# A two-layer graph attention kernel: 105 edge slices without overlap, with carried maxima and sums, in place of 108 that overlap

### What does this kernel compute?

```python
def gat_conv(x, src, dst, W, att_src, att_dst, bias, n_nodes):
    h = (x @ W).reshape(n_nodes, 4, 64)
    a_src = (h * att_src).sum(-1)
    a_dst = (h * att_dst).sum(-1)
    alpha = leaky_relu(a_src[src] + a_dst[dst])
    m = segment_max(alpha, dst)
    e = exp(alpha - m[dst])
    denom = segment_sum(e, dst)
    w = e / clip(denom, 1e-16)[dst]
    return segment_sum(w[:, :, None] * h[src], dst).reshape(n_nodes, 256) + bias

# 12500 nodes, 212500 edges sorted by dst, every node with a loop to itself;
# gat_conv adds a second loop
x = x + gat_conv(relu(gat_conv(layernorm(x), ...)), ...)   # two layers
x = x + ffn(layernorm(x))    # 8 experts, the 2 that the router picks
```

### Which lines change?

The list is cut into 105 slices of 1,920 entries, all of them new. A node that straddles two slices is finished by the second: the forward scan over the partitions begins with the value that the slice before ended with, and the row of sums of the straddling node is picked from the old accumulator, scaled to the new maximum and added to the new accumulator as one more product. To this end ScalarE copies the accumulator into SBUF (`kept_acc`), and VectorE reads that copy. ScalarE computes the own term before the first copy of turned one-hots. The compaction of the list works on 2 pieces per partition instead of 4, with 6 shift rounds instead of 5.

```diff
-SUB = 4
-ROOM = 404
-SHIFT_BITS = 5
+SUB = 2
+ROOM = 806
+SHIFT_BITS = 6
...
-    NC = -(-M // (CAP - HEAD))
-    CE = -(-M // NC)
-    OV = CAP - CE
+    NC = -(-M // CAP)
...
# TensorE, agg_block
-                            pe.wait_ge(s["acc_read"], b - 1)
+                            pe.wait_ge(s["kept_ok"], b - 1)
...
+                            if t == 2 and not (isinstance(b, int) and b == 0):
+                                pe.wait_ge(s["kept_ok"], b)
+                                pe.matmul(p_carry, pick[1 - q][:, 1:2], kept_acc[:, 0:HW], start=True, stop=True).then_inc(s["brought"], 1)
+                            if t == T - 1 and not (isinstance(b, int) and b == 0):
+                                pe.wait_ge(s["carry_in"], b)
+                                pe.matmul(p_acc[q][:, 0:HW], ident[0:1, :], carry_row[:], start=False, stop=False)
...
# ScalarE
+                    def pick_rows(b, q):
+                        return nc.scalar.copy(pick[q][:], chunk_base[:, 1:3, bass.ds(b, 1)].rearrange("p k n -> p (k n)"))
+
+                    def keep(b, q, s=s):
+                        act.wait_ge(s["main_done"], b + 1)
+                        if not (isinstance(b, int) and b == 0):
+                            act.wait_ge(s["acc_read"], b)
+                        pick_rows(b, q)
+                        nc.scalar.copy(kept_acc[:], p_acc[q][:, 0:GW]).then_inc(s["kept_ok"], 1)
...
+                        if not first:
+                            keep(b - 1, 1 - q)
                         if not (isinstance(b, int) and b < 2):
                             (projected if l == 0 else features)(b - 2, half - 1, q)
+                        if not first:
+                            own_exp(b - 1, *before3)
                         if not last:
                             copy_onehots(b + 1, 1 - q, (0,))
-                        if not first:
-                            own_exp(b - 1, *before3)
                         act.wait_ge(s["logit_ok"], b + 1)
-                        nc.scalar.activation(G[r][:, :, D:HW], logit[:], ACT.Exp)
+                        nc.scalar.activation(G_all[r][:, 0:T + 1, D:HW], logit[:], ACT.Exp)
...
# VectorE
-                        acc = p_acc[q]
+                        acc = kept_acc
                         if i == 0:
-                            dve.wait_ge(s["main_done"], b + 1)
+                            dve.wait_ge(s["kept_ok"], b + 1)
...
+                            c_before = ch.do(vec.tensor_copy(carF[:, 0:1], carF[:, P:P + 1]))
...
-                        vec.tensor_tensor_scan(carF[:, 1:P + 1], row_pen[:, 0, :], rows[:, 0, :], -BIG, ALU.add, ALU.max)
+                        vec.tensor_tensor_scan(carF[:, 1:P + 1], row_pen[:, 0, :], rows[:, 0, :], carF[:, 0:1], ALU.add, ALU.max)
...
+                            brought = alpha[0:1, T, :]
+                            cb = ch.do(vec.tensor_tensor(brought, vF[0:1, :, 0], spread[0:1, 0, 0:HEADS], ALU.max))
...
+                            cb = ch.do(vec.tensor_tensor(brought, brought, spread[0:1, 0, HEADS:2 * HEADS], ALU.add))
...
+                            cb = ch.do(vec.scalar_tensor_tensor(brought, brought, SLOPE, brought, ALU.mult, ALU.max))
...
+                            vec.scalar_tensor_tensor(peak[0:1, T, :], runmax[0:1, 0, :], SLOPE, runmax[0:1, 0, :], ALU.mult, ALU.max)
...
+                            if i == 5 and later:
+                                dve.wait_ge(s["brought"], b)
+                                share = G_all[r][0:1, T, D:HW]
+                                vec.tensor_tensor(carry_row[:, 0:D].rearrange("p (h c) -> p h c", h=HEADS), p_carry[:, 0:D].rearrange("p (h c) -> p h c", h=HEADS), share.unsqueeze(2).to_broadcast([1, HEADS, C]), ALU.mult)
+                                vec.tensor_tensor(carry_row[:, D:HW], p_carry[:, D:HW], share, ALU.mult).then_inc(s["carry_in"], 1)
```

More of the change, by code:

```diff
@@ L39 @@
 TB = 5
-HEAD = 40
-SUB = 4
-ROOM = 404
-SHIFT_BITS = 5
+SUB = 2
+ROOM = 806
+SHIFT_BITS = 6
 BIG = 1.0e30
@@ L50 @@
 STARTS_AT = 18
-LIST_AT = 12
+LIST_AT = 13
 class Chain:
@@ L132, in build @@
     NTURN = (TG + TURN - 1) // TURN
-    assert KT == 2 and NB * NBLK == N and NG * GRP == NB and NT * TB == NB and EC * ER == E and LP * SUB == EC and M >= CAP and NC * CE - M + 1 <= P and OV + 1 <= P and SUB * ROOM <= EC
+    assert KT == 2 and NB * NBLK == N and NG * GRP == NB and NT * TB == NB and EC * ER == E and LP * SUB == EC and NC * CAP - M + 1 <= P and SUB * ROOM <= EC
     def dram(name, shape, dt=F32):
         return nc.dram_tensor(name, shape, dt).ap()
-    dpad = dram("dpad", (NC * CE + OV + 2,))
-    spad = dram("spad", (NC * CE + OV,), I32)
+    dpad = dram("dpad", (NC * CAP + 2,))
+    spad = dram("spad", (NC * CAP,), I32)
     tables = [dram("table1", (NP, HWX)), dram("table2", (NP, HWX))]
@@ L163, in build @@
         p_mean = p_h[:, 300:300 + KT]
+        p_carry = p_expand[0:1, 128:128 + D + HEADS]
         ident = sb("ident", [P, P])
@@ L170, in build @@
         block_base = sb("block_base", [P, NB])
-        chunk_base = sb("chunk_base", [P, 2, NC])
+        chunk_base = sb("chunk_base", [P, 3, NC])
         row_iota = sb("row_iota", [P, 1])
@@ L194, in build @@
         zero_i = sb("zero_i", [1, P], I32)
-        firsts = sb("firsts", [1, 2, NC])
+        firsts = sb("firsts", [1, NC])
         base_count = sb("base_count", [1, 2, NC])
@@ L213, in build @@
         pack_a, pack_b = (a[:].rearrange("p q j d -> p (q j d)")[:, 0:EC] for a in (xng_all, xg_all))
-        new_src, new_dst = dst_i[:, 0:SUB * ROOM], pack_a[:, 0:SUB * ROOM]
+        new_src, new_dst = dst_i[:, 0:SUB * ROOM], (pack_b, pack_a)[SHIFT_BITS % 2][:, 0:SUB * ROOM]
         stats_p = sb("stats", [P, TB, 6])
@@ L242, in build @@
         parts_rest = sb("parts_rest", [P, 2 * HEADS])
-        owned = [sb(f"owned{q}", [P, 1]) for q in range(2)]
+        pick = [sb(f"pick{q}", [P, 2]) for q in range(2)]
+        kept_acc = sb("kept_acc", [P, GW])
+        carry_row = sb("carry_row", [1, HW])
         node_iota_b = sb("node_iota_b", [P, P], BF16)
@@ L260, in build @@
         carB = sb("carB", [HEADS, P + 1])
-        runmax = sb("runmax", [P, T, HEADS])
-        alpha = sb("alpha", [P, T, HEADS])
-        logit = sb("logit", [P, T, HEADS])
+        runmax, peak = sb("runmax", [P, T, HEADS]), sb("peak", [P, T + 1, HEADS])
+        alpha = sb("alpha", [P, T + 1, HEADS])
+        logit = sb("logit", [P, T + 1, HEADS])
         self_s = sb("self_s", [P, 8, HEADS])
@@ L336, in build @@
         L = []
+        one_layer = (("sum_ok", "hh_done", "hh_copied"), ("norm_ok", "xres_ok", "stored2"))
         for l in range(2):
@@ L340, in build @@
                 "carry_ok", "back_done", "logit_ok", "exp_ok", "prod_ok", "main_done", "acc_read", "sarg_ok", "sexp_ok",
-                "feat_ok", "ft_done", "ft_copied", "hh_done", "hh_copied", "epi_done", "norm_ok")}
-            for n in ("src_ok", "dst_ok", "xres_ok", "stored", "stored2"):
+                "feat_ok", "ft_done", "ft_copied", "hh_done", "hh_copied", "epi_done", "norm_ok", "kept_ok", "brought", "carry_in") if n not in one_layer[1 - l]}
+            for n in (n for n in ("src_ok", "dst_ok", "xres_ok", "stored", "stored2") if n not in one_layer[1 - l]):
                 d[n] = [sem(f"{n}_l{l}_{q}") for q in range(2)]
@@ L423, in pad_lists @@
                     sp.wait_ge(s_zero, 4)
[L424 to L427, removed]
+                    sp.dma_start(dpad[0:1].rearrange("(a n) -> a n", a=1), sentinel[:, 0, 0:1]).then_inc(s_pad, 16)
+                    sp.dma_start(dpad[bass.ds(1 + M, NC * CAP + 1 - M)].rearrange("(a n) -> a n", a=1), sentinel[:, 1, 0:NC * CAP + 1 - M]).then_inc(s_pad, 16)
+                    sp.dma_start(spad[bass.ds(M, NC * CAP - M)].rearrange("(a n) -> a n", a=1), zero_i[:, 0:NC * CAP - M]).then_inc(s_pad, 16)
                 def zero_tails():
@@ L437, in store_lists @@
                     sp.wait_ge(s_list, 1)
-                    move_rows(sp, dpad[bass.ds(OV + 1, M)].rearrange("(p k) -> p k", p=ER), new_dst, s_pad)
-                    move_rows(sp, spad[bass.ds(OV, M)].rearrange("(p k) -> p k", p=ER), new_src, s_pad)
+                    move_rows(sp, dpad[bass.ds(1, M)].rearrange("(p k) -> p k", p=ER), new_dst, s_pad)
+                    move_rows(sp, spad[0:M].rearrange("(p k) -> p k", p=ER), new_src, s_pad)
                 def load_starts():
-                    sp.wait_ge(s_pad, 16 * 14)
-                    sp.dma_start(firsts[:, 0, :], bass.AP(dpad.tensor, dpad.offset + (OV + 1), [[M, 1], [CE, NC]])).then_inc(s_firsts, 16)
-                    sp.dma_start(firsts[:, 1, 1:NC], bass.AP(dpad.tensor, dpad.offset + CE, [[M, 1], [CE, NC - 1]])).then_inc(s_firsts, 16)
+                    sp.wait_ge(s_pad, 16 * 13)
+                    sp.dma_start(firsts[:], bass.AP(dpad.tensor, dpad.offset + 1, [[M, 1], [CAP, NC]])).then_inc(s_firsts, 16)
                 extra = {1: pad_lists, 3: zero_tails, LIST_AT: store_lists, LIST_AT + 1: load_starts}
```

(69 more changed lines are left out.)

7 lines of the change are left out of this document (3 added, 4 removed).

### Where does the old version spend its time?

One profiled execution on the slowest core, in us unless ns is written; L12 is line 12 of the kernel. 1 busy time (PEld: TensorE's weight loads), 2 busy tenths in 40 slices (PEclk: granted clock), 3 DMA queues, 4 the chain that ended last, 5 costly groups with the idle time before them and its releaser, 6 DMA issues.

```text
span 4896.5 us, 104082 instructions
## 1 busy us (share of the span) xinstructions
PE 3787.3 (77%) x26481; PEld 2962.9 (61%) x26481; DVE 3874.4 (79%) x18883; ACT 1736.2 (35%) x3654; POOL 3157.2 (64%) x3374
## 2 busy tenths in 40 slices
PE   8677777777777777775777777777777777779999
PEld 6455555555555555554555555555555555569998
DVE  7577777777777777776888888888888888967777
ACT  7433333333333333332333333333333333344444
POOL 5577777777777777766777777777777777600000
PEclk9788888888888888887777777777777777789999
DMA  7444444444444444444555555555555555434342
GB/s 212 126 125 123 125 122 125 122 124 123 125 122 125 124 123 124 123 110 113 142 146 142 146 141 147 142 147 141 147 142 141 146 140 146 124 90 100 84 100 72
DMA packets 400211, 629.74 MB, mean 129 GB/s; under 512 B 132992, under 2 KB 290163, under 8 KB 399855
## 3 DMA queue, kind: packets, MB, share of 16 engines
q0 software_dynamic: 155520, 438.15, 33.9%
q1 hardware_dynamic: 244351, 188.52, 14.2%
HBM read 541.28 MB, written 85.22 MB: 128 GB/s over the span
## 4 chain that ended last, share of the span: by engine, by line
PE 24%; POOL 24%; issue 22%; DVE 20%; DMA 7%; ACT 3%; DVEq 1%; SPq 0%; ACTq 0%; POOLq 0%
POOL G L654 24%; PE p_acc L814 8%; DMA G<-table,src_w 6%; PE p_acc L902 3%; PE p_st L898 3%; DVE G L1535 2%; ACT hs L1032 2%; DVE onehot_b L1334 2%; DVE x L1402 2%; PE p_rows L781 2%; PE p_h L902 1%; PE p_xt L902 1%; PE p_st L741 1%; DVE rs L1318 1%; PE p_rows L898 1%
## 5 line engine op out<-in xcount | busy, mean ns | idle before, releaser
L654 POOL DMA_INDIRECT G<-table,src_w x3240 | 3078.2, 950 | 1040.6 <-issue 942.2
L814 PE MATMUL p_acc<-G,onehot 128*128 128x265 f32 x6480 | 2083.7, 482 | 109.5 <-DVE G L1535 109.5
L814 PEld LDWEIGHTS p_acc<-G,onehot 128*128 128x128 f32 x6480 | 1517.5, 244 | 464.4 <-DVE G L1535 114.4
L1535 DVE TENSOR_TENSOR G<-G,p_h 128x512 f32<-128x512 f32 x1728 | 1049.9, 646 | 16.8 <-DVE x L1402 13.6
L1334 DVE TENSOR_SCALAR onehot_b<-node_iota_b,dloc 128x128 bf16<-128x128 bf16 x3240 | 726.9, 272 | 0.1
L741 PE MATMUL p_st<-ident_b,onehot_b 128*128 128x128 bf16 x3240 | 306.2, 247 | 407.1 <-DVE onehot_b L1334 407.0
L741 PEld LDWEIGHTS p_st<-ident_b,onehot_b 128*128 128x128 bf16 x3240 | 218.8, 110 | 518.3 <-DVE onehot_b L1334 259.6
L752 PE MATMUL p_expand<-parts_q,onehotT 128*128 128x8 bf16 x9720 | 327.7, 168 | 255.8 <-ACT onehotT L984 255.4
L984 ACT COPY onehotT<-p_st 128x1024 bf16<-128x1024 bf16 (+1 forms) x432 | 412.1, 954 | 313.4 <-PE p_st L741 304.3
L752 PEld LDWEIGHTS p_expand<-parts_q,onehotT 128*128 128x128 bf16 x9720 | 303.9, 104 | 278.1 <-ACT onehotT L984 274.9
L1008 ACT COPY hT<-p_xt 128x256 f32<-128x256 f32 x216 | 80.5, 373 | 1017.5 <-PE p_xt L765 1017.5
(11 more groups left out here) (288 smaller groups left out, 6434.2 us busy)
## 6 DMA issues: line engine op xcount, KB each, us to landing
G<-table,src_w POOLq DMA_INDIRECT x3240
hself<-table SPq DMA_DIRECT2D x216, 132.0 KB, 2.3
table<-hout SPq DMA_DIRECT2D x108, 132.0 KB, 1.8
x_d<-x SPq DMA_DIRECT2D x108, 128.0 KB, 2.5
xn_d<-xn SPq DMA_DIRECT2D x108, 128.0 KB, 2.9
xT_d<-hT SPq DMA_DIRECT2D x108, 128.0 KB
xres<-in_x SPq DMA_DIRECT2D x107, 128.0 KB, 2.5
G<-xT_d SPq DMA_DIRECT2D x25, 500.0 KB, 6.9
```

Of the source, the lines that this page charges most:

```text
L654: pool.indirect_dma_start(out=G[r][:, t, 0:HWX], out_offset=None, in_=tables[l], in_offset=bass.IndirectOffsetOnAxis(ap=src_w[q][:, t:t + ...
L814: m = pe.matmul(p_acc[q][:, 0:GW], onehot[q][:, t, :], G[r][:, t, :], start=(t == 0), stop=(t == T - 1))
L1535: vec.tensor_tensor(hv, hv, p_weight[:, t0:t1, :].unsqueeze(3).to_broadcast([P, t1 - t0, HEADS, C]), ALU.mult).then_inc(s["prod_ok"], 1)
```

### How fast was the old version?

| | us |
|---|---|
| median of 3 runs | 4895.02 (4891.23 to 4898.39) |
| profiled execution, its own time | 4898.31 |
| profiled execution, span | 4896.5 |
| VectorE busy | 3874.4 (79%) |
| TensorE busy, matmuls | 3787.3 (77%) |
| GpSimd busy | 3157.2 (64%) |
| ScalarE busy | 1736.2 (35%) |

### What did the forecast say?

GpSimd's gathers were taken to set the pace at 18.8 us per slice, with added work stalling VectorE in the second layer. 4895 - 113 + 105 + 4 gave about 4890 us, range 4835 to 4960 us.

### What happened to the run time?

About level: a run takes 0.2% more time than it did.

The changed kernel takes 4906.22 us (median of 16 runs, 4897.89 to 4912.12) against 4896.18 us (16 runs, 4891.23 to 4903.46): the ratio is 1.002, with a 95% interval of 1.0012 to 1.0027. It is slower by about 10 us, although six slices of gathers are gone. The profiled execution after the change took 4897.89 us, the fastest of its 16, and that of before 4898.31 us; so the two traces hold a difference of 0.4 us, and the 10 us between the medians stand in no trace.

A forecast was written before the change was run, and what follows sets the result against it.

The forecast's parts named there:

- What goes: six slices of gathers, 113 us: GpSimd, both layers: gathers take 18.8 us per slice; 105 slices instead of 108 save 113 us if nothing else becomes slower.
- First layer: VectorE's idle 4.6 us per slice hold the addition: First layer: VectorE, idle 294 of 1,200 us, absorbs the added work; GpSimd keeps the pace and 56 us are saved.
- Second layer: the delayed sum stalls VectorE: Second layer: a sum 1.3 + 0.6 us later stalls VectorE, costing 0.9 to 1.2 us per slice, about 105 us.
- the prediction's terms make 49: Second layer: about 105 us added over 105 slices, against 56 us saved there by fewer gathers.
- TensorE 1.3 us, ScalarE 0.6 us, VectorE near 1 us: Added per slice behind the sum: two float32 products, ScalarE's copies of 0.38 and 0.19 us, some eight small VectorE operations.
- The reordering takes back 0.58 us per slice of the second layer: Second layer: ScalarE's new order removes VectorE's wait for the own term, 0.58 us per slice.
- The sum: Whole kernel: 4895 - 113 + 105 + 4, about 4890 us, nearly even; break-even at 1.08 us per slice.
- 4 for the list: List compaction: the longer compaction costs a few us, entered as 4 us.

### Why was the prediction right in some of its parts and wrong in its sign?

The forecast was 4890 us, a little faster; the kernel became 10 us slower, inside the range of 4835 to 4960 us but on the other side of the 4896 us of before. **The main cause of the outcome is that the two added TensorE products stand in the ring that sets the pace of the slices (the sum on TensorE, its copy on ScalarE, own term and weighted rows on VectorE, then the next sum): with these two products alone, in the old kernel with 108 slices, the time rose by 97 us to 4996.7 us, and with both narrowed from 260 to 4 columns the changed kernel fell by 74 us to 4832.3 us.** Six slices fewer can bring 6 x 18.8 = 113 us, and the kernel became 10 us slower, so 123 us were lost elsewhere: 74 us of them go with the columns of the two products; the other 49 us are the copy, the small operations and what is left of the products, which no run tells apart.

**What goes: six slices of gathers, 113 us.** Right as the most that could be won. Both layers ran at the gathers' pace before, or at one equal to it: in the old kernel, with the own term ahead of the first copy of turned one-hots, VectorE no longer waited for the own term, but longer for the gathers, and the layers stayed at 2067.7 and 2037.8 us (2064.5 and 2039.0 before).

**First layer: VectorE's idle 4.6 us per slice hold the addition, GpSimd keeps the pace, 56 us are saved.** This is the step that failed. The layer became 34.5 us shorter, not 56. Its waits of VectorE (700 to 1900 us: total, times, longest), before and then after:

```profile
DVE vF L1429 <- DMA G<-table,src_w: 193.5, 64, 3.3
DVE self_s L1367 <- PE p_acc L814: 48.4, 64, 0.8
```

```profile
DVE self_s L1384 <- ACT kept_acc L1038: 124.5, 63, 2.1
DVE row_pen L1473 <- PE p_rows L780: 75.4, 53, 2.5
```

VectorE's idle time was taken for slack, but only 3.0 of the 4.6 us per slice were a wait for the gathers; most of the rest it waited for the sum (0.8 us) and the own term (0.4 us). What was added to the ring is, by an estimate from the traces after, 1.58 us of products, 0.6 us of copy and 0.8 us of VectorE, as much as these 3.0 us, with 0.4 us taken back by the new order. In the new kernel the wait for the gathers is not in the list: VectorE waits 2.0 us in each slice for the copied sum, and for TensorE's turned rows besides. With both products narrowed the layer took 2015.4 us, 14.6 us less, and VectorE waited for the gathers again, 142.5 us in 64 slices. The lost 22 us stand in two places. The gathers ran at 18.90 us per slice instead of 18.79 (11 us over 105 slices); each was itself longer, 955 ns instead of 947 between 700 and 1900 us, and why is open. The pause between their end and the second layer grew from 34.82 to 45.96 us (11 us), as the work behind them lagged.

**Second layer: the delayed sum stalls VectorE; 0.9 to 1.2 us more per slice, about 105 us.** Right in mechanism, somewhat too high in size: a slice took 19.69 us instead of 18.88, 0.81 us more, 85 us over 105 slices; the layer as a whole is 27.9 us longer, and what follows it 5.9 us, where the prediction's terms make 49. VectorE waited for the sum 85 times, about once in each slice, 92.7 us, where it had waited 15 times in 90 slices.

**TensorE 1.3 us, ScalarE 0.6 us, VectorE near 1 us.** The products were sized by the wide ones, 2 x 0.32 us for a product; in the chain after the change they stand with 0.95 and 0.63 us, 1.58 together. The way from the end of the sum to VectorE's first reading takes 0.6 us with the copy, as foreseen. VectorE's busy time grew by 0.8 us per slice in the first layer and 0.6 us in the second.

**The reordering takes back 0.58 us per slice of the second layer.** Right in kind: with ScalarE's old order put back, the changed kernel took 5003.8 us. So the new order is worth 98 us, 0.42 us per slice in the second layer, less than the 0.58, and 0.54 us in the first, where the prediction had not counted it. Without it the change would have cost 2.2%.

**The sum.** The terms made -56 and +49 us for the layers and 4 for the list, -3 together; the traces show -34.5, +33.8 (27.9 and 5.9) and 0.3, -0.4 together. The errors of 21 us in the first layer and of 15 the other way in the second nearly cancelled, so that the forecast came within 16 us is luck, and terms this far off could not give the sign of a difference of 5 us. The 10 us between the medians can't be put to a line, since the execution with a trace was the fastest of 16. Within the changed kernel's runs the time goes with TensorE's granted clock: the three at 0.807, the traced one among them, took 4897.9 to 4901.2 us, the other 13, at 0.802 to 0.806, 4903.2 to 4912.1 us; why the clock differs from run to run is open.

VectorE's own additions are not the main cause: without the widest, a scaling of 256 numbers of 0.40 us in each slice, the time didn't fall but rose to 4932.7 us, and with the products narrowed VectorE kept all of its operations. Why it rose is open but for a part that goes with TensorE's clock, told at the end. The other additions of VectorE were not left out by themselves. Open as well is what holds the second layer at 19.2 us per slice, above the gathers' 18.8, when the products are narrow: the copy, the small operations and what is left of the products (0.43 us) were not told apart.

### What carries over to other kernels?

Before work is removed from the engine that sets the pace, write down the next ring of waits with the length of all its members, and put each addition into it: an engine's idle time says little, since an engine inside the ring is idle while the others have their turn. A product with a single row or column on one side isn't cheap for that: with 260 columns the two took 0.95 and 0.63 us in the chain of products, with 4 columns 0.12 and 0.31 us, and the kernel took 31 us less when the first of them stood where TensorE waited anyway. An exchange that brings nothing in the layers under one bound (the own term ahead of the copy: no change there) can be worth 98 us under the next one, so such trials should be repeated after the bound has moved.

### What did the runs show of the hardware?

Once in six slices, when the loop begins anew, VectorE stands still without a wait that the profile names. The Trainium skill says of this, on the page Runtime: NRT & Kernel Launch (Instruction fetch mechanics), that a taken branch out of the prefetched window makes the engine wait for instructions; the traces agree with a stall there (48.2 us in 14 of them after the change), but none shows what was fetched.

What was not expected is what TensorE's clock does in that slice, and that its price more than doubled with the change. Two such slices before, then two after (the clock is the first of the last three numbers):

```profile
core 0: us, PE busy (x) PEld busy (x) DVE busy (x) ACT busy (x) POOL busy (x), PEclk, DMA share, GB/s
2973.19:2996.17 22.98, 16.54 (x102) 12.51 (x102) 16.40 (x89) 6.44 (x15) 17.50 (x19) 0.65 0.52 138
...
3087.03:3109.22 22.19, 15.35 (x102) 11.64 (x102) 16.32 (x89) 6.43 (x15) 16.95 (x18) 0.73 0.53 140
```

```profile
2971.96:2994.13 22.17, 16.42 (x106) 11.28 (x106) 16.96 (x96) 7.00 (x16) 14.32 (x16) 0.73 0.48 125
...
3090.52:3115.09 24.57, 18.21 (x106) 12.03 (x106) 17.11 (x96) 7.00 (x16) 14.38 (x16) 0.64 0.44 112
```

With a granted clock of 0.65 instead of 0.73 such a slice took 0.8 us longer before; with 0.64 instead of 0.73 it took 2.4 us longer after the change, where the ring with TensorE in it sets the pace. Of all 13 such slices between 2340 and 3900 us, 6 before and 7 after had a clock of 0.65 or less; they took 0.8 us longer on average than the others before, 2.0 us after. The timeline of TensorE after the change, in the first and in the second of these slices:

```profile
2984.93 0.27 PE L780 MATMUL p_rows<-ident,rF 128*4 128x128 f32 x1 [2.26 <-DVEq L1461]
...
2985.37 1.06 PE L819 MATMUL p_acc<-G,onehot 128*128 128x265 f32 x4
...
3103.53 0.38 PE L780 MATMUL p_rows<-ident,rF 128*4 128x128 f32 x1 [3.54 <-DVEq L1461]
...
3104.34 1.98 PE L819 MATMUL p_acc<-G,onehot 128*128 128x265 f32 x4
```

After an idle time of 2.26 us four records of the sum, behind four short turns of rows, took 1.06 us; after one of 3.54 us the same four took 1.98 us, the lower of the clock's two levels (1.2 instead of 2.4 GHz). The Trainium skill, on the page TensorE: Matmul & The Clock Gate (What's actually happening), knows only a full and a half clock, and the factor of nearly two agrees. This is also where the first added product, put ahead of the sum products, lost part of its gain (4874.9 us in all): the ordinary slices of the second layer were 0.3 us shorter, but the first slices of the loops took 24.4 us on average instead of 23.5, 11 of 13 at a clock of 0.65 or less. Without VectorE's widest added operation all 13 ran at 0.64 and took 24.5 us, and with the two products alone in the old kernel 12 of 13 at 0.64, 24.5 us against 22.7 before.
